# Graph network kernel: the copy of message rows set between two table adds, and ten first nodes loaded at once

**Profiler page.** The page is one execution under the profiler, slowest core; times in us unless marked ns, Lnnn a source line. Parts: engine busy times, 40 slices in busy tenths (PEclk is TensorE's granted clock), DMA queues, the critical chain, the costliest instruction groups (busy, mean ns, idle before and its releaser), DMA issues. The chain is left out here.

```text
span 10073.6 us, 84087 instructions
## 1 busy us (share of the span) xinstructions
PE 4532.0 (45%) x22658; PEld 2801.3 (28%) x22658; DVE 1861.8 (18%) x4868; ACT 1237.6 (12%) x2056; POOL 5965.2 (59%) x6272
## 2 busy tenths in 40 slices
PE   3443433434344343446984444444444444444445
PEld 1222222222222222225872222222222222222223
DVE  2111111111111111115763000000000000000002
ACT  0000000000000000004664000000000000000001
POOL 6666666666666666661003666666666666666663
PEclk7666666666666666668995666666666666666666
DMA  3222222222222222224551121111121122111211
GB/s 79 68 67 66 69 67 67 67 66 70 65 69 67 66 69 67 67 69 124 169 157 51 45 47 46 45 46 45 45 47 44 46 47 45 46 45 45 46 44 34
DMA packets 800215, 638.45 MB, mean 63 GB/s; under 512 B 532451, under 2 KB 618703, under 8 KB 799368
## 3 DMA queue, kind: packets, MB, share of 16 engines
q1 hardware_dynamic: 553308, 326.50, 11.9%
q0 software_dynamic: 200416, 208.55, 10.8%
q10 hardware_dynamic: 46400, 102.52, 3.1%
HBM read 528.15 MB, written 108.90 MB: 63 GB/s over the span
## 5 line engine op out<-in xcount | busy, mean ns | idle before, releaser
L371 POOL DMA_INDIRECT Z<-in_x_dram,src_idx x3125 | 2969.5, 950 | 1616.1 <-issue 894.1
L1198 POOL DMA_INDIRECT X<-x_scratch,src_idx x3125 | 2965.5, 949 | 1616.5 <-issue 901.3
L416 PE MATMUL PS<-ZT,W_sb 128*64 128x320 f32 x2500 | 1185.9, 615 | 2741.5 <-ACT ZT L456 2338.7
L1220 PE MATMUL PS<-hot_c,msg_c 128*64 128x48 f32 x6250 | 814.6, 252 | 1961.9 <-issue 1959.8
L1220 PEld LDWEIGHTS PS<-hot_c,msg_c 128*64 128x64 f32 x6250 | 640.3, 167 | 2369.8 <-issue 2265.7
L416 PEld LDWEIGHTS PS<-ZT,W_sb 128*64 128x64 f32 x2500 | 393.1, 183 | 3175.2 <-issue 2378.7
L522 DVE BATCH_NORM_STATS2 stats<-PS 128x320 f32 (+1 forms) x624 | 279.4, 490 | 3679.6 <-remote 3450.7
L456 ACT ACTIVATE ZT<-PS 128x640 f32<-128x640 f32 x625 | 426.1, 702 | 4158.4 <-remote 3324.1
L1257 DVE TENSOR_TENSOR table<-table,PS 64x48 f32 x625 | 130.2, 208 | 4018.1 <-DMA shares_scratch<-counts 2834.1
L1209 PE MATMUL PS<-E,ident 128*128 128x320 f32 x1250 | 688.7, 620 | 298.1 <-issue 285.0
L1240 ACT ACTIVATE msg_c<-PS 128x320 f32<-128x320 f32 x625 | 257.8, 437 | 4271.7 <-DMA counts_scratch<-table 2535.8
(11 more groups left out here) (135 smaller groups left out, 2488.5 us busy)
## 6 DMA issues: line engine op xcount, KB each, us to landing
Z<-in_edge_attr_dram SPq DMA_DIRECT2D x625, 160.0 KB
E<-in_edge_attr_dram SPq DMA_DIRECT2D x625, 160.0 KB
h_scratch<-h_ring ACTq DMA_DIRECT2D x312, 320.0 KB
hT<-h_scratch SPq DMA_DIRECT2D x312, 320.0 KB
Z<-in_x_dram,src_idx POOLq DMA_INDIRECT x3125
X<-x_scratch,src_idx POOLq DMA_INDIRECT x3125
x_nodes<-in_x_dram SPq DMA_DIRECT2D x1, 3125.0 KB
x_ring<-in_x_dram SPq DMA_DIRECT2D x25, 125.0 KB
```

The source lines that it names most:

```text
L371: nc.gpsimd.indirect_dma_start(out=Z[:, r, j, 0:D], out_offset=None, in_=x, in_offset=bass.IndirectOffsetOnAxis(ap=src_idx[:, n:n + 1], ax ...
L416: nc.tensor.matmul(PS[ab * D:(ab + 1) * D, bank + c, 0:HC], W1_sb[:, :], ZT[:, s % 2, c * HC:(c + 1) * HC], start=True, stop=True)
L1198: nc.gpsimd.indirect_dma_start(out=X[:, r, j, :], out_offset=None, in_=x1_dram, in_offset=bass.IndirectOffsetOnAxis(ap=src_idx[:, n:n + 1] ...
L1220: last = nc.tensor.matmul(PS[D:P, SUMS + s % SUMS, 0:WIN], msg[:, s % RING, j, :], hot[:, s % RING, j, :], start=(j == 0), stop=(j == TG - 1))
```

**Old kernel.**

| what | value |
|---|---|
| median of 3 runs | 10074.07 us (10064.76 to 10077.02) |
| the profiled execution, own time | 10075.42 us |
| its span in the trace | 10073.6 us |
| TensorE matmul busy, whole span | 45% |
| TensorE matmul busy, 4900 to 5100 us (inside the stage) | 186.20 of 200 us |
| VectorE busy there | 154.29 of 200 us |
| ScalarE busy there | 134.21 of 200 us |
| granted TensorE clock there, share of full speed | 1.00 |
| share of time in which the DMA engines are busy there | 0.58 |

**Computes.**

```python
def _mlp(h, W, b, gamma, beta):
    h = h @ W + b
    mu = jnp.mean(h, axis=0)
    var = jnp.var(h, axis=0)
    h = (h - mu) * jax.lax.rsqrt(var + EPS) * gamma + beta
    return h * jax.nn.sigmoid(h)
row, col = (edge_index[0], edge_index[1])
msg = _mlp(jnp.concatenate([x[row], edge_attr], axis=1), W1, b1, g1, be1)
sums = jax.ops.segment_sum(msg, col, num_segments=N)
cnt = jax.ops.segment_sum(jnp.ones((msg.shape[0],), msg.dtype), col, num_segments=N)
agg = sums / jnp.maximum(cnt, 1.0)[:, None]
return _mlp(jnp.concatenate([x, agg], axis=1), W2, b2, g2, be2)
```

**Change tried.** VectorE's order in a turn becomes: one-hot of pair q+1, first add of pair q-1, copy of pair q, second add of pair q-1. The registers are loaded ten at a time, ahead of the first and the eleventh slot of a body; the last, short body goes on loading five at a time. For that the row of first nodes is stored without padding, five to a group instead of eight.

```diff
-        base_row = sb(ctx, "base_row", [1, SB, 8], int32)
+        base_row = sb(ctx, "base_row", [1, SB, S], int32)
...
+        def load_ten_windows(dve, i):
+
+            dve.load(pair_regs[0] + pair_regs[1], base_row[0:1, ds(i, 2), 0:S].rearrange("o a q -> o (a q)"))
+            return pair_windows(dve, 0), pair_windows(dve, 1)
...
-                    nc.vector.tensor_copy(base_row[:, :, 0:S], base_in[:, :].rearrange("o (sb q) -> o sb q", q=S))
+                    nc.vector.tensor_copy(base_row[:, :, :], base_in[:, :].rearrange("o (sb q) -> o sb q", q=S))
...
                             one_hot(k, q + 1, 1 if slots < BODY and q + 1 == slots // 2 else 2)
-                            take(k, q, 2)
                             for s in (2 * q - 2, 2 * q - 1):
-                                if s >= 0 and s % S == 0:
+                                if s % 2 == 1:
+                                    take(k, q, 2)
+                                if s >= 0 and s % (2 * S) == 0 and slots == BODY:
+                                    firsts[s // S], firsts[s // S + 1] = load_ten_windows(dve, at(k, 4, s // S))
+                                elif s >= 0 and s % S == 0 and slots < BODY:
                                     firsts[s // S] = load_pair_windows(dve, at(k, 4, s // S), s // S % 2)
                                 if s >= 0 or -1 in firsts:
                                     add(k, s, firsts)
```

**Estimate beforehand.** A closed chain of sum, add and copy was to bound the segment-sum stage: ten pairs 21.7 us plus 0.2 make 21.9 against 19.34, 2.56 us more a body, times 31 bodies 79 us. Forecast 10153 us, between 10115 and 10185.

**After the run.** Slower: a run takes 1.5% more time than it did.

The kernel with the change takes 10227.29 us (median; 10223.99 to 10233.55) against 10075.19 us (10064.08 to 10082.55) of the kernel before on the same chip: ratio 1.0153, 95% interval 1.0142 to 1.0163. It is slower by 152 us, where 79 us were forecast, and lies above the forecast range.

What follows compares the result with a forecast made beforehand.

Steps and rivals of the forecast that it cites:

- The closed chain: Silu and segment-sum stage: sum 1.35, add 0.21, copy 0.42, signal 0.13 and two hand-overs in a circle, 2.17 us a pair.
- the hand-over from the sum to the add: Segment-sum stage, from TensorE's sum to VectorE's add: one of two more hand-overs estimated at 0.03 us each.
- The load of ten registers: VectorE in the segment-sum stage: loads of ten and loop turn mostly hide in its slack, 0.2 us a body allowed.
- What was removed: Segment-sum stage: two register-load waits a body and the short wait between adds go; body was 2.0 us above ten times 1.73.
- the second add came 0.81 us late: Kernel before, pair with a register load between its adds: second add 0.81 us late, TensorE idle 0.50 us.
- The high end: Segment-sum stage: a chain of about 2.25 us a pair with an exposed load, kernel at 10185 us.
- The low end: Segment-sum stage: a chain of 2.08 us a pair, kernel at 10115 us.
- The way to the other side: Segment sum's signal well ahead of its modelled end: chain near 1.73 us, 62 us less, 10012 us; chance of faster 0.06.

**Why the prediction had the direction and one of the two causes, and only half the size.**

The kernel became 152 us slower, 150 of them in the Silu and segment-sum stage. The main cause is the place of VectorE's copy: moved alone, with the register loads left as they were, it made the kernel 1.0105 times as long (1.0088 to 1.0121) and the stage 107.2 us longer. The second cause is the load of ten registers from packed rows: alone it made the kernel 1.0040 times as long (1.0026 to 1.0055) and the stage 39.2 us longer.

**The closed chain: right, and sized too small.** The prediction said that the copy of pair q, behind the first add of pair q-1, would have to wait for the segment sum of q-1, and that the segment sum of q waits for the copy, so that sum, add and copy follow one another in a circle of 2.17 us a pair where TensorE before was issued a sum each 1.73 us. The trace shows the circle: VectorE idles 0.69 us until the sum, TensorE 0.39 us until the copy, and the pair takes 2.28 us. A copy shortened from 0.42 to 0.29 us, with the shed tile given to ScalarE, shortened the pair to 2.15, so the copy is a link and neither TensorE nor ScalarE sets the pace. What was too small is the hand-over from the sum to the add: it was put at 0.03 us, for which the prediction names no row, and VectorE's add starts 0.15 us behind the modelled end of the sum. That makes the pair 0.11 us longer than forecast, 1.1 us in a body of ten pairs and 34 us in 31 bodies. The trace of the kernel before has this distance, where the stage begins and the first add waits for the first sum:

```profile
4647.45 2.14 PE L650 MATMUL PS<-hot,msg 128*128 128x96 f32 x10
...
4649.74 0.20 DVE L695 TENSOR_TENSOR table<-table,PS 64x48 f32 x1 [1.62 <-PE PS L650]
```

The sum ends at 4649.59 and the add starts 0.15 us later. With it the circle comes to 2.29 us and the same working to 117 us more, 10191 us, which is already above the forecast range. Part of the 0.15 us is the sequencer's. The add's place in the table stands in a register, and an operation on registers that belongs to the add comes first; in the kernel after, for the add at 5009.01, it starts at 5008.9, about 0.05 us behind the sum's end, and takes 57 ns:

```profile
L700 DVEq FUSED_REGOPS  x1: 57/57/57, 5008.9 to 5008.9; - x1
```

The Trainium skill, in "Perfetto Trace Analysis", section "Tensor Engine Instruction (MATMUL, LD_WEIGHTS)", says that the end of a matmul in a profile is computed and that the semaphore goes out only once PSUM has acknowledged the writes; the 0.05 us here agree with a signal behind that end, not ahead of it.

**The load of ten registers: the step that failed.** The prediction gave 0.2 us a body to both loads of ten and the turn of the loop, as VectorE would have idle time in which they mostly hide. The first load of a body did hide (1.08 us, in a pair of 2.29), and the turn cost 0.09. But the second takes 2.30 us, and it held up its pair to 3.46 us, 1.18 more than the others: 37 us in 31 bodies. The trace lists the load among the sequencer's operations of VectorE, and the add behind it in the program started only 0.45 us after its end, so a load, with that tail, costs what it lasts beyond the idle time. The cause of the 2.30 us is a line for which the prediction has no term: the row of first nodes went from 8 integers to 5. With it a load starts at multiples of 20 bytes instead of 32, and those that do not start at a multiple of 16 took twice as long (1.18 us for 0.59 with five registers, 2.30 for 1.08 with ten). With rows of ten padded to 48 bytes, and the loads of five on rows of 32 again, every load of ten took 1.06 to 1.09 us and the kernel 10177.78 us, ratio 1.0110 (1.0093 to 1.0127).

**What was removed: right, and it counted as forecast.** The two waits at loads between the adds, the turn of the loop and the rest came to 2.0 us a body above ten times 1.73, and the chain swallowed them. The prediction's reading that the second add came 0.81 us late takes the whole idle time for the load: without a load the second add also started 0.15 us behind the first, so the load's part was 0.66 us. The sum went by the body and was not touched by this. With the old loads in place, the copy moved, a load that held VectorE up for 0.65 us between the adds no longer showed at TensorE. So the gain of loading ten at once had already gone when the copy was moved: there was idle time for the loads, but the idle time was the loss.

**The sum.** Per body: ten pairs longer by 0.55 us, 5.5; the slow load 1.18; the turn 0.09; less the 2.04 us of waits that were there before: 4.73 us, measured 4.76. In 31 bodies 148 us, and the stage as GpSimd's wait shows it grew by 150.3. The forecast of 79 us lacks 34 us of hand-over and 33 us of slow load (1.27 us with the turn, for 0.2). The high end, a circle of 2.25 us with an exposed load, leaves some 0.4 us a body for loads and turn, where 1.27 were measured. The low end does not come out of its own circle: ten pairs of 2.08 us, with nothing for the loads, give 10119 us and not 10115.

**The way to the other side** that the prediction named, a signal of the sum well ahead of its modelled end, did not come: what waits for the sum starts behind that end, the register operation by 0.05 us and the add by 0.15.

**What to carry to other kernels.**

Before an operation is moved to fill a wait, look at what it now stands behind. Here VectorE ran its operations in the order of the program, so a copy behind an add that waits for TensorE waits for TensorE too, and as TensorE waits for the copy the two no longer overlap (1.73 us a pair became 2.28, with TensorE, VectorE and ScalarE all idler). A chain of this kind is summed from its links with the hand-overs at their real distance. Where the steady loop shows no row for a hand-over, look at the first and the last turn of the stage: there operations wait that never wait in between (here the first add, 0.15 us behind the sum). And a change to the layout of a small table of indices is part of the sum: look at the sequencer's rows for the loads that read it, not only at the engine's.

**What the runs showed of the hardware that was not expected.**

- A load of registers by VectorE's sequencer depends on where its row starts in the tile. Five registers: 0.59 us from each row of 32 bytes; from rows of 20 bytes 0.60 us at each fourth and 1.18 us at the other three. Ten: 1.08 us at a multiple of 16 bytes, in rows of 48 bytes at every row, and 2.30 us at 40 bytes behind a multiple of 80. The Trainium skill, in "DMA: Bandwidth & Descriptors", section "Latency and other measured facts", gives a floor of about 600 ns for a `tensor_load`; the quick five lie there with 0.59 us, but VectorE's load of the single register of the tile `flag` took 0.32 us in the kernel after, so 600 ns was no floor here. Why a start off the multiple of 16 doubles the time no run here shows.
- VectorE's add starts 0.15 us behind the modelled end of the sum it waits for, while ScalarE's copy starts 0.04 us behind that of the transposes (5008.70 and 0.71 us, to 5009.45). The engine is not what makes the two differ: in the kernel before, VectorE's first copy of the stage and ScalarE's, which wait for the same transposes, both start at 4646.63. The add, unlike the copies, has an operation on registers of 57 ns ahead of it. Whether the add would start closer to the sum without it was not tried.
